# The low part of a layer-3 input tile is written four rounds later

**Trace summary.** The page is one execution under the profiler, slowest core; times in us unless marked ns, Lnnn a source line. Parts: engine busy times, 40 slices in busy tenths (PEclk is TensorE's granted clock), DMA queues, the critical chain, the costliest instruction groups (busy, mean ns, idle before and its releaser), DMA issues.

```text
span 229.1 us, 3356 instructions
## 1 busy us (share of the span) xinstructions
PE 223.9 (98%) x1118; PEld 186.0 (81%) x1118; DVE 143.2 (63%) x237; ACT 110.1 (48%) x180; POOL 40.1 (18%) x43
## 2 busy tenths in 40 slices
PE   7999999999999999999999999999999999999993
PEld 7888898878788797788898888888878888889993
DVE  2667789998666969967678944444644492235222
ACT  2637985696364764248485423264466352222220
POOL 2928003230003441400001000000044430000000
PEclk9999999999999999999999999999999999999999
DMA  4499764336447311353050023000500002304102
GB/s 145 115 314 142 97 101 115 70 59 98 71 77 119 52 16 17 56 80 44 3 92 1 0 40 51 5 0 0 94 0 0 0 0 43 47 5 70 24 0 92
DMA packets 73032, 13.49 MB, mean 59 GB/s; under 512 B 69023, under 2 KB 72439, under 8 KB 73015
## 3 DMA queue, kind: packets, MB, share of 16 engines
q1 hardware_dynamic: 72006, 12.21, 30.9%
q0 software_dynamic: 480, 0.53, 1.3%
q10 hardware_dynamic: 528, 0.52, 0.7%
HBM read 10.11 MB, written 2.10 MB: 53 GB/s over the span
## 4 chain that ended last, share of the span: by engine, by line
PE 89%; DVE 4%; DMA 2%; issue 2%; ACT 1%; SPq 0%; DVEq 0%
PE hid_ps L758 13%; PE hid_ps L760 12%; PE hid_ps L759 12%; PE acc L758 11%; PE acc L759 11%; PE acc L760 11%; PE pairs L763 2%; PE acc L980 1%; PE acc L979 1%; PE acc L978 1%; DMA idx<-in_itok_B_dram 1%; PE acc L763 1%; DMA w_raw<-in_L_cond_W_dram 1%; PE pairs L909 1%; PE pairs L876 1%
## 5 line engine op out<-in xcount | busy, mean ns | idle before, releaser
L1172 ACT ACTIVATE hid_hi<-hid_ps 128x512 fp32r<-128x512 f32 x32 | 19.1, 597 | 55.5 <-PE hid_ps L760 55.5
L1368 DVE SCALAR_TENSOR_TENSOR hid_lo<-hid_ps,hid_hi 128x512 fp32r<-128x512 f32 x32 | 21.9, 685 | 31.7 <-ACT hid_hi L1172 31.7
L1167 ACT ACTIVATE hid_hi<-hid_ps,bias 128x512 fp32r<-128x512 f32 x32 | 22.1, 689 | 34.2 <-PE hid_ps L760 34.0
L1186 DVE TENSOR_TENSOR hid_lo<-hid,hid_hi 128x512 fp32r<-128x512 f32 x32 | 22.2, 694 | 12.5 <-ACT hid L1170 12.3
L758 PE MATMUL hid_ps<-res_hi,wi_hi 128*128 128x512 f32 x64 | 25.6, 400 | 0.2
L758 PE MATMUL acc<-hid_hi,fc_hi 128*128 128x512 f32 x64 | 25.6, 401 | 0.0
L758 PE MATMUL hid_ps<-res_hi,fc_hi 128*128 128x512 f32 x64 | 25.6, 400 | 0.0
L760 PE MATMUL hid_ps<-res_hi,fc_lo 128*128 128x512 f32 x64 | 25.4, 396 | 0.0
L759 PE MATMUL acc<-hid_lo,fc_hi 128*128 128x512 f32 x64 | 25.4, 396 | 0.0
L759 PE MATMUL hid_ps<-res_lo,wi_hi 128*128 128x512 f32 x64 | 25.4, 396 | 0.0
L760 PE MATMUL hid_ps<-res_hi,wi_lo 128*128 128x512 f32 x64 | 25.3, 396 | 0.0
(11 more groups left out here) (199 smaller groups left out, 444.4 us busy)
## 6 DMA issues: line engine op xcount, KB each, us to landing
out_dram<-out_tok SPq DMA_DIRECT2D x24, 64.0 KB, 2.0
raw<-in_L_cond_fc_w_dram SPq DMA_DIRECT2D x2, 512.0 KB, 7.1
raw<-in_L_cond_wi_dram SPq DMA_DIRECT2D x16, 64.0 KB, 2.3
raw<-in_L_cond_wo_dram SPq DMA_DIRECT2D x32, 32.0 KB, 2.0
x_tok<-in_x_dram SPq DMA_DIRECT2D x16, 64.0 KB, 2.3
x_tok<-x_tok SPq DMA_DIRECT2D x32, 32.0 KB, 2.0
x_tok<-in_x_dram ACTq DMA_DIRECT2D x1, 512.0 KB, 3.6
raw<-in_L_cond_weight_dram SPq DMA_DIRECT2D x2, 256.0 KB, 3.0
```

The lines of the kernel that those rows point to most:

```text
L1167: fn(dst, hid_ps[:, arg % 2], ACT.Gelu, bias=bias_fc1(j)).then_inc(hid_hi_s, 1)
L1172: fn(dst, hid_ps[:, arg % 2], ACT.Relu).then_inc(hid_hi_s, 1)
L1186: return v.tensor_tensor(lo, whole, hi.bitcast(F32), ALU.subtract)
L1368: v.scalar_tensor_tensor(out=hid_lo[:, s], in0=hid_ps[:, arg % 2], scalar=0.0, in1=hid_hi[:, s].bitcast(F32), op0=ALU.max, op1=ALU.subtrac ...
```

**Old kernel.**

- median of 3 runs: 230.61 us (230.25 to 232.06)
- the profiled execution: 230.77 us, span 229.1 us
- TensorE matmul busy: 223.9 us, 98%
- TensorE weight load busy: 186.0 us, 81%
- VectorE busy: 143.2 us, 63%
- ScalarE busy: 110.1 us, 48%
- GpSimd busy: 40.1 us, 18%
- granted TensorE clock: 1.0 throughout
- chain that ended last: 89% TensorE, 4% VectorE, 2% DMA, 2% issue

**Task.**

```python
# layer 2 (tokens x 256 -> 1024 -> 256)
h = gelu(x @ fc1_w.T + fc1_b, approximate=False)
x = x + concatenate([h @ fc2_w.T + fc2_b, h @ experts_w[index].T + experts_b[index]], axis=-1)
# layer 3 (tokens x 256 -> 1024 -> 256), wi and wo each with two low-rank terms added
h = relu(x @ wi.T + 2 * (x @ common_wi_a.T) @ common_wi_b.T + 2 * (x @ experts_wi_a[i].T) @ experts_wi_b[i].T)
x = x + h @ wo.T + 2 * (h @ common_wo_a.T) @ common_wo_b.T + 2 * (h @ experts_wo_a[i].T) @ experts_wo_b[i].T
```

**Patch.** VectorE's subtraction for res_lo of phase 1 (layer 2 of tile 1) stands in round 22 of the plan in place of round 18. In round 18 it stood behind hid_lo 17 and ahead of the sum of a weight piece and of the stage "s" of tile 2. In round 22 it stands behind hid_lo 21; the next stages for VectorE are those of round 23: hid_lo 22, the transpose of the expert blocks (blocks_turn) and x2_lo of tile 2. The subtractions of the other phases stay where they were.

```diff
@@ -43,6 +43,7 @@
 PHASES = [(2, 0), (2, 1), (3, 0), (2, 2), (3, 1), (2, 3), (3, 2), (3, 3)]
 CHUNKS = 8
 LAG = 2
+RES_1_LO_AT = 22
 WI_WO_AT = (8, "wi_0"), (11, "wo_0"), (14, "wi_1"), (16, "wo_1")
@@ -114,8 +115,10 @@
             plan.append(("up", g))
         if 1 <= g <= total:
             plan.append(("hid_lo", g - 1))
-        if g >= LAG + 1 and (g - LAG - 1) % CHUNKS == CHUNKS - 1:
+        if g >= LAG + 1 and (g - LAG - 1) % CHUNKS == CHUNKS - 1 and (g - LAG - 1) // CHUNKS != 1:
             plan.append(("res_lo", (g - LAG - 1) // CHUNKS))
+        if g == RES_1_LO_AT:
+            plan.append(("res_lo", 1))
         plan += extra.get(g, [])
         if LAG <= g < total + LAG:
             plan.append(("down", g - LAG))
```

**Forecast.** TensorE, busy for 98% of the span, was taken to bound the kernel. Removing both hid_lo waits, 2 x 0.39 = 0.78 us, gave 230.61 - 0.78 = 229.8 us, between 229.3 and 230.7.

**After the run.** The edit hardly moved the run time (-0.37%).

The changed kernel takes 229.84 us (median, 229.54 to 233.04), the kernel before 230.59 us beside it. The ratio is 0.9963, with a 95% interval from 0.9949 to 0.9977: 0.37% faster, a gain that is small but clear of the noise.

A forecast was written before the change was run, and what follows sets the result against it.

The forecast's parts named there:

- first wait: TensorE at up 20, waiting for hid_lo until 90.68: two steps took 0.85 us, 0.39 more than 0.46; would go.
- two waits for hid_lo: TensorE's weight loads near the change, 1.1 us in all; both go, 2 x 0.39 = 0.78 us off its path.
- head start: VectorE in round 18: without the 1.23 us in front, hid_lo ends near 89.5, not 90.68, before TensorE wants it.
- the second wait: TensorE one round after up 20: same VectorE queue, put at the same price, 0.39 us; would go too.
- The 1.23 us that the prediction counted: VectorE's subtraction for res_lo of tile 1, starting at 86.53: its length, taken from in front of hid_lo.
- The place in round 22: VectorE between hid_lo 21 and 22: idle time there; res_lo of tile 2 has 1.66 us slack against 1.23 inserted.
- The forecast way to a loss: Subtraction and transpose push res_lo of tile 2 past round 24's start; TensorE waits more than it won, about 231.2 us.

**Why the prediction came out right, and the step of it that did not hold.**

The main cause of the measured gain is that VectorE's small sum var_eps (the variance plus epsilon of tile 2's layer norm) now runs before GpSimd's 2.4 us subtraction for the low part of the weight piece wo_1, and no longer inside it, as the moved subtraction of VectorE no longer stands ahead of it. In the kernel before, var_eps took 0.86 us and ended 0.03 us after GpSimd's operation; behind it in VectorE's queue stands hid_lo 19 (hid_lo n is the low part of hidden chunk n), for which TensorE's up 21 waits (up n is the first product of chunk n; it needs hid_lo n-2). It came late, and up 21 started 0.67 us late. After the change var_eps took 0.17 us and was over 0.03 us before GpSimd began. In the kernel before with GpSimd's operation cut short and nothing else changed, TensorE won 0.44 us between up 19 and up 24. With VectorE's subtraction put last in round 18 as well, it won 0.79 us, as much as by the change, and the kernel took 229.86 us, against 229.84 for the change and 230.6 before. The remaining 0.35 us are a first wait, for hid_lo 18, and taking that one away alone won nothing.

- The forecast was 229.8 us (229.3 to 230.7, a range that holds the unchanged time too) and the measurement 229.84. TensorE as the limit, its two waits for hid_lo as all that there was to win, and 0.78 us as their price were right: between the first matmuls of up 19 and up 24 the trace after is 0.79 us shorter, and it stays ahead to the end.
- The first wait was read rightly as VectorE's queue, in which the subtraction for tile 1 stood ahead of hid_lo 18: this ended 3.02 us after the start of up 19, while up 20, which waits for it, starts at 2.81 where nothing holds it; after the change it ended at 1.26. The head start was mis-sized: forecast as about 1.2 us, measured as 3.02 - 1.26 = 1.76 us. The subtraction had also held the queue for 0.53 us, in which it waited for ScalarE's high part, and this went with it. With only that idle time taken away (the subtraction last in round 18) hid_lo 18 ended at 2.39 and the first wait was gone.
- The step that failed: the second wait, for hid_lo 19, "is the same queue on VectorE", so that without the 1.23 us in front this hid_lo would be early too. With the subtraction cut from 1.23 to 0.18 us in its old place the kernel took 230.66 us, no gain at all: var_eps grew to 1.90 us, up to the end of GpSimd's operation, and one wait of 0.9 us stood where there had been two. With GpSimd's operation cut short in the kernel before, and the subtraction left where it was, the second wait was gone and the kernel took 230.19 us. That the forecast number held was luck: the change had enough head start to get in front of GpSimd. To start first, var_eps needed more than 1.56 us (4.79 after the start of up 19, against 3.23 for GpSimd) and had 1.76. The 1.23 us that the prediction counted would not have been enough. The hint was in the trace before: an operation on 128x4 elements that took 0.86 us, where the same line took 0.17 elsewhere, and the chain that ended last leads through it.
- The place in round 22 was free, as forecast. VectorE was not idle just before it, though, because the next operations on tile 2 were held up in their turn (3.38 us in place of 1.66); still the low part of tile 2 ended 1.39 us before TensorE needed it (1.66 before the change). The forecast way to a loss did not come about.

The Trainium skill, page SBUF — State Buffer, section "Who interferes with whom", says that VectorE and GpSimd share one pair of SBUF ports, that VectorE operations in a two-port mode need it, those with two SBUF inputs too against a GpSimd instruction that reads SBUF, and that whichever of the two comes second waits until the other's instruction has ended. The traces here agree for VectorE as the second: var_eps started 0.53, 0.92 and 1.56 us after GpSimd's operation in three kernels and ended 0.03 us or less after it in each. The runs show the hold, and that it is gone where GpSimd's operation is cut short; that the two meet at a port is what the page states.

**What to carry to other kernels.**

Time that a small operation takes far above its usual length can be a wait in disguise: compare the durations of one line with each other, and look for what ended at the same instant on GpSimd, before putting the delay down to the queue. Removing work from a queue brought nothing here, where a later operation was held to a fixed end; what counted was whether that operation got in front of the one that held it. And an early stage without urgent readers can cost more than its duration when it also waits for another engine at the head of an in-order queue.

**What the runs showed of the hardware.**

- While GpSimd subtracted two 128x1024 operands in SBUF (2.40 us), VectorE's TENSOR_SCALAR on 128x4 elements took 0.86, 1.50 or 1.90 us in place of 0.17, by when it started, and always ended with GpSimd.
- In the changed kernel it was the SCALAR_TENSOR_TENSOR with two operands in SBUF that was caught: the first of four took 2.20 us in place of 0.48 and ended at 93.15, 0.28 us after GpSimd's operation (92.87).
- Before and after the change alike, VectorE's SCALAR_TENSOR_TENSOR for h_lo, 64x512 with two operands in SBUF, was held by another of GpSimd's subtractions. In the kernel before it took 1.71 us in place of 0.68 (82.37 to 84.08), while GpSimd's subtraction for a piece of wi ran from 81.12 to 83.54. It cost TensorE nothing.
- Not caught: in the kernel before, a later hid_lo, one of whose inputs lies in PSUM, started at 188.49 and took 0.65 us with GpSimd subtracting from 187.01 to 189.42. In the kernel with the subtraction last in round 18, the four batch-norm aggregates took their usual 0.38 us at 91.81, with GpSimd running from 91.30 to 93.70. They read SBUF alone, with one input, as the held var_eps does. So the hold goes by the operation and by where its inputs lie, and a group of held operations that nobody waited for cost nothing: 1.72 us of such time in the changed kernel left TensorE's steps at 0.23 us.
- The margin that makes the change work is 0.03 us (var_eps over at 90.44, GpSimd starting at 90.47) in the profiled execution, and a profile's spans on GpSimd are rough. Of the 22 executions of the changed kernel 17 took 229.93 us or less, below the fastest of the kernel before (230.22), so these had the gain; whether any of the other five missed it is open.
